# A quantising factor formed as the lesser of two numbers, one copy of the last unit moved to VectorE, and no fillers ahead of the last turning

## The edit

The factor by which a row is multiplied before rounding was 127 r / max(m r, eps), with m the largest magnitude and r the reciprocal root of the mean square. It is now min(127 / m, 127 r / eps): the reciprocal of m needs no r, and r comes scaled already because the mean square is multiplied by a constant. The value max(m r, eps), which the later rescaling needs, is formed as a separate step (`D6` and `D20`), which stands behind the multiplications in most places of VectorE's list. For unit 3 the second turned piece (two chunks of 128 columns and one of 64 rows) is copied by VectorE, ahead of `2D25`, and the 15 fillers ahead of `3D24` are taken out, with the two waits in them. The lists for VectorE differ in units 0 to 2 only in where D6, D20 and a few neighbours stand. Cut to its core:

```diff
 "DVE"
-    3C6 2D20 2D21 2D26 3C7 2D22 2D27 3C10 3D0 3D3 3D4 3D5 3D6 3D7 1D23 3D8 3D9 1D25 2D23 3D10 3D12 3D13 3D14
-    3D15 3D16 3D17 3D28 3D18 3D19 3D20 3D21 3D22 3D26 3D23 3D27 2D25 3D25
+    1D26 1D22 2D14 2D15 3C4 2D17 2D28 0D25 2D18 1D27 2D19 3C6 2D21 2D26 3C7 2D22 2D27 3C10 3D0 3D3 3D4 3D5 3D7 1D20
+    1D23 3D8 3D6 3D9 1D25 2D20 2D23 3D10 3D12 3D13 3D14 3D15 3D16 3D17 3D28 3D18 3D19 3D21 3D22 3D26 3D27 3D20 3D23
+    3D24 2D25 3D25
...
 "PE"
-    3W4 3W5 0D25 3C6 3C7 3C9 3C8 1D24 3W6 2D24 3W7 1D25 3W8 3D11 3D12 3D14 2D25 3W9 3W10 3W11 3W12 3W13 3W20 3W21 3W22 3W23 3W24 3W25 3W26 3W27 3W28 3W29
-    3D24
-    3D25
+    3D11 3D12 3D14 2D25 3D24 3D25
...
+    STEP = QUANT_EPS / 127.0, QUANT_EPS / (127.0 * ROOT)
...
-                                24: [(hbt_copied, u, 1)], 25: [(xo_ready, u, 0)]}[k]}[stage]()
+                               24: [(hbt_copied, u, 1)] if u < NU - 1 else [(hbt_copied, u, 0), (hbt_last, 0, 0)], 25: [(xo_ready, u, 0)]}[k]}[stage]()
...
-                    act.activation(qv[p][:, piece], hid[p][:, piece], ACT.Square,
+                    act.activation(qv[p][:, piece], hid[p][:, piece], ACT.Square, scale=STEP[1],
                                    accum_out=rs[p][:, 1, half:half + 1]).then_inc(ss_ready.sem, 1)
                 if k == 24:
                     for i, (a, b) in enumerate(((0, HA), (HA, HK - 1))):
+                        if u == NU - 1 and i == 1:
+                            break
...
             def quantise(which, u, step, src, scratch, dst, ready):
-                dve.wait_ge(chain.sem, last[u])
+                if step != 2:
+                    dve.wait_ge(chain.sem, last[u])
                 if step == 0:
-                    ins = dve.tensor_scalar(c[4], c[3], c[2], QUANT_EPS / (1.0, ROOT)[which], ALU.mult, ALU.max)
+                    ins = dve.reciprocal(c[5], c[3])
                 if step == 1:
-                    ins = dve.reciprocal(c[5], c[4])
+                    ins = dve.scalar_tensor_tensor(c[5], c[5], 127.0, c[2], ALU.mult, ALU.min)
                 if step == 2:
-                    ins = dve.scalar_tensor_tensor(c[5], c[5], 127.0, c[2], ALU.mult, ALU.mult)
+                    scaled[u] = chain.mark(dve.tensor_scalar(c[4], c[3], c[2], 127.0, ALU.mult, ALU.max))
+                    return
...
                 if 4 <= k <= 8:
-                    if k == 4:
+                    if k == 5:
                         dve.wait_ge(d_rs.sem, d_rs.at(u))
...
-                    if k == 18:
+                    if k == 19:
                         dve.wait_ge(rms_ready.sem, rms_ready.at(u))
...
+                if k == 24:
+                    n = HK - 1 - HA
+                    src = score_buffer(u, "D", 24)[:, 1, 0:HA * P // 2].bitcast(BF16)
+                    dve.wait_ge(hbt_ready.sem, hbt_ready.at(u, 1))
+                    dve.tensor_copy(hbT[p][:, HA:HK - 1, :].rearrange("p a b -> p (a b)"), src[:, 0:n * P])
+                    dve.tensor_copy(hbT[p][0:HR, HK - 1, :], src[0:HR, n * P:(n + 1) * P]).then_inc(hbt_last.sem, 1)
...
             def keep_warm(u, k):
-                if u > 0 and k == 20:
-                    pe.wait_ge(hc_ready.sem, hc_ready.at(u, 1))
-                if u > 0 and k == 26:
-                    pe.wait_ge(rms_ready.sem, rms_ready.at(u))
...
                         if u == NU - 1 and c == HA:
-                            pe.wait_ge(hbt_copied.sem, hbt_copied.at(u, 1))
+                            pe.wait_ge(hbt_last.sem, 1)
```

More of the change, by code:

```diff
@@ L68 @@
     "DVE": """
[L69 to L78, removed]
@@ L79 @@
-    3C6 2D20 2D21 2D26 3C7 2D22 2D27 3C10 3D0 3D3 3D4 3D5 3D6 3D7 1D23 3D8 3D9 1D25 2D23 3D10 3D12 3D13 3D14
-    3D15 3D16 3D17 3D28 3D18 3D19 3D20 3D21 3D22 3D26 3D23 3D27 2D25 3D25
+    0A0 0I1 0A1 0A2 0I0 0A3 0I4 0O1 1A0 1A2 0I3 0I5 1A1 0H0 1A3 0H1 2A0 0H2 0H3 0H4 0H5 0H6 0H7 0I2 2A2 0M0 2A1 3A0
+    2A3 1H0 1H1 1H2 1H3 0F0 0Q0 0R0 1H4 1H5 0R1 1H6 1H7 0R2 1M0 0R4 2H0 2H1 3A2 0R5 0E0 0R6 0Y0 0E1 0Y1 0S0 0Q3 0E2
+    0Y2 0E3 2H2 2H3 0Y3 2H4 2H5 3A1 0E4 0Y4 2H6 2H7 0E5 3A3 0Y5 2M0 0E6 0Y6 0Q4 0Q5 0E7 0Y7 0E8 0Y8 1F0 0J0 0C0 1R0
@@ new lines @@
+    0C1 1R1 0C4 1R2 1R4 3H0 3H1 1E0 0C6 1Y0 1R5 1R6 1E1 1Y1 0C7 1E2 1Y2 2F0 1E3 1Y3 3H2 3H3 0C9 2R0 1E4 0C10 1Y4 1E5
+    2R1 3H4 1Y5 3H5 0D0 1E6 0D3 1Y6 3H6 3H7 1E7 0D4 1Y7 0D5 0D6 0D9 2R2 0D7 0D8 3M0 1E8 1Y8 2R4 0D12 2E0 2Y0 0D10 0D14
+    0D13 0D15 2R5 2E1 2R6 2Y1 2E2 0D16 2Y2 1J0 0D28 1C0 2E3 2Y3 2E4 2Y4 1C1 1C4 2E5 2Y5 2E6 2Y6 0D17 1C6 3F0 3R0 3R1
+    1C7 2E7 2Y7 2E8 2Y8 3R2 1C9 3R4 3R5 3R6 3E0 3E1 3Y0 3Y1 0D18 2J0 0D19 0D21 0D26 0D22 0D27 3E2 3Y2 3E3 3Y3 2C0 1C10
+    2C1 3E4 3Y4 3E5 3Y5 1D0 2C4 3E6 3Y6 0D20 0D23 1D3 1D4 2C6 1D5 1D7 1D8 1D6 1D9 2C7 2C9 3E7 3Y7 1D10 2C10 2D0 2D3
@@ L81 @@
+    3E8 1D12 3Y8 1D13 2D4 2D5 1D14 1D15 1D16 2D7 2D6 2D9 2D8 1D17 1D28 2D10 3J0 1D18 3C0 1D19 2D12 3C1 2D13 1D21 2D16
+    1D26 1D22 2D14 2D15 3C4 2D17 2D28 0D25 2D18 1D27 2D19 3C6 2D21 2D26 3C7 2D22 2D27 3C10 3D0 3D3 3D4 3D5 3D7 1D20
+    1D23 3D8 3D6 3D9 1D25 2D20 2D23 3D10 3D12 3D13 3D14 3D15 3D16 3D17 3D28 3D18 3D19 3D21 3D22 3D26 3D27 3D20 3D23
+    3D24 2D25 3D25
     """,
     "PE": """
-    0K0 0W0 0W1 0O0 0O1 0H0 0C2 0H2 1C2 0H4 0H6 1K0 0W2 0W3 0W4 0W5 0M0 0W6 0X0 0W7 0W8 0W9 0W10 0X2 0V0 0X4 0V1
@@ L84 @@
[L84 to L88, removed]
@@ L89 @@
-    2Z0 3X4 2E4 2T3 2Z1 3V1 3X6 2E5 1C3 3V2 3V3 2Z2 2T4 1C4 2E6 2Z3 2Z4 1C6 2T5 3C2 1C7 2Z5 2T6 2E7 2E8 3R1 2Z6
-    2T7 3R3 2T8 3E0 3E1 2Z7 2Z8 3T0 3T1 3E2 3E3 3Z0 3T2 1C10 0D24 3T3 3E4 3E5 2C3 3Z1 3T4 2C4 3E6 3Z2 3T5 2C6
-    3E7 2C7 3T6 1D11 3Z3 2C10 1D12 3E8 1D14 3Z4 3T7 3Z5 3T8 3Z6 3Z7 3Z8 2D11 2D12 3W0 3W1 3C3 2D14 3C4 3W2 3W3
-    3W4 3W5 0D25 3C6 3C7 3C9 3C8 1D24 3W6 2D24 3W7 1D25 3W8 3D11 3D12 3D14 2D25 3W9 3W10 3W11 3W12 3W13 3W20 3W21 3W22 3W23 3W24 3W25 3W26 3W27 3W28 3W29
-    3D24
@@ L94 @@
-    3D25
+    0K0 0W0 0W1 0O0 0O1 0H0 0C2 0H2 1C2 0H4 0H6 1K0 0W2 0W3 0W4 0W5 0M0 0W6 0X0 0W7 0W8 0W9 0W10 0X2 0V0 0X4 0V1 0X6
+    0W11 0V2 1H0 0V3 1H2 0W12 0G0 0W13 2K0 0W14 1H4 0W15 0W16 0W17 0W18 0W19 0W20 1H6 0W21 0R1 0R3 1M0 2H0 0E0 0E1 1X0
+    0T0 0W22 0W23 0S0 0T1 1X2 1V0 0E2 1X4 0E3 0T2 0Z0 2H2 0Z1 0E4 2H4 0T3 0Z2 0E5 2H6 0Z3 0T4 1V1 0E6 2M0 1V2 1X6 0T5
+    0Z4 0Z5 2X0 1V3 0T6 0E7 2X2 0E8 0T7 2V0 0Z6 2X4 0T8 0Z7 0Z8 2V1 2X6 2V2 0C3 1R1 0C4 1R3 2V3 3H0 1E0 1E1 0C6 2C2
+    1T0 0C7 1E2 1T1 1Z0 1E3 1T2 1Z1 3H2 1E4 1T3 3K0 1E5 0C10 1Z2 3H4 1T4 1Z3 1E6 2R1 1T5 1Z4 3H6 1E7 1T6 1Z5 1E8 2R3
@@ new lines @@
+    3M0 1T7 1Z6 0D11 2E0 0D12 0D14 1T8 1Z7 2E1 3X0 2T0 1Z8 2E2 2T1 3X2 3V0 2E3 2T2 2Z0 3X4 2E4 2T3 2Z1 3V1 3X6 2E5 1C3
+    3V2 3V3 2Z2 2T4 1C4 2E6 2Z3 2Z4 1C6 2T5 3C2 1C7 2Z5 2T6 2E7 2E8 3R1 2Z6 2T7 3R3 2T8 3E0 3E1 2Z7 2Z8 3T0 3T1 3E2
+    3E3 3Z0 3T2 1C10 0D24 3T3 3E4 3E5 2C3 3Z1 3T4 2C4 3E6 3Z2 3T5 2C6 3E7 2C7 3T6 1D11 3Z3 2C10 1D12 3E8 1D14 3Z4 3T7
+    3Z5 3T8 3Z6 3Z7 3Z8 2D11 2D12 3W0 3W1 3C3 2D14 3C4 3W2 3W3 3W4 3W5 0D25 3C6 3C7 3C9 3C8 1D24 3W6 2D24 3W7 1D25 3W8
+    3D11 3D12 3D14 2D25 3D24 3D25
@@ L402, in program @@
         hbt_copied = sig("hbt_copied", 2)
+        hbt_last = sig("hbt_last")
         dn_ready = sig("dn_ready")
@@ L1024, in quantise @@
                     last[u] = chain.mark(ins)
-                    if step == 0:
-                        scaled[u] = last[u]
                 else:
@@ L1036, in last_block @@
                     chain.done(dve.bn_aggr(d_mv[:, :], d_st[:, :]))
-                    dve.tensor_scalar(d_ve[p][:, :], d_mv[:, 1:2], 1.0 + RMS_EPS, LN_EPS * RMS_EPS,
-                                      ALU.mult, ALU.add).then_inc(d_var.sem, 1)
+                    dve.tensor_scalar(d_ve[p][:, :], d_mv[:, 1:2], (1.0 + RMS_EPS) * STEP[0] ** 2,
+                                      LN_EPS * RMS_EPS * STEP[0] ** 2, ALU.mult, ALU.add).then_inc(d_var.sem, 1)
                     last[u] = chain.mark(dve.tensor_scalar(w[p][:, :], xr[u][:, :], d_mv[:, 0:1], None, ALU.subtract))
@@ L1050, in last_block @@
                     dve.wait_ge(chain.sem, scaled[u])
-                    dve.tensor_scalar(c[6], c[4], 0.5 / 127.0, wmean[:, 0:1], ALU.mult, ALU.mult)\
+                    dve.tensor_scalar(c[6], c[4], 0.5 / 127.0 * STEP[0], wmean[:, 0:1], ALU.mult, ALU.mult)\
                        .then_inc(gate_scale.sem, 1)
-                    both_scaled[u] = chain.mark(dve.tensor_scalar(c[7], c[4], 1.0 / (127.0 * ROOT), wmean[:, 1:2],
+                    both_scaled[u] = chain.mark(dve.tensor_scalar(c[7], c[4], STEP[0] / (127.0 * ROOT), wmean[:, 1:2],
                                                                   ALU.mult, ALU.mult))
@@ L1081, in last_block @@
                     dve.wait_ge(ss_ready.sem, ss_ready.at(u, 1))
-                    dve.scalar_tensor_tensor(column(1, u, 7), column(1, u, 0), RMS_EPS, column(1, u, 1), ALU.add, ALU.add)\
+                    dve.scalar_tensor_tensor(column(1, u, 7), column(1, u, 0), RMS_EPS * STEP[1] ** 2, column(1, u, 1), ALU.add, ALU.add)\
                        .then_inc(ms_ready.sem, 1)
                 if k in (18, 19, 20, 21, 22, 26, 27):
```

(6 more changed lines are left out.)

## The program it belongs to

```python
def _rmsnorm(x, eps=1e-06):
    return x * jax.lax.rsqrt(jnp.mean(x * x, axis=-1, keepdims=True) + eps)

def _act_quant(x):
    scale = 127.0 / jnp.clip(jnp.max(jnp.abs(x), axis=-1, keepdims=True), EPS)   # EPS = 1e-5
    return jnp.clip(jnp.round(x * scale), -128, 127) / scale

def _bitlinear(x, w):
    xn = _rmsnorm(x)
    xq = _ste(xn, _act_quant(xn))
    wq = _ste(w, _weight_quant(w))
    return jnp.einsum('bsd,hd->bsh', xq, wq)
gate = jax.nn.silu(_bitlinear(x, w1))
up = _bitlinear(x, w2)
return _bitlinear(gate * up, w3)          # 256 -> 704 -> 256
```

## Baseline

| | |
|---|---|
| median of 3 runs (lowest to highest) | 226.13 us (225.25 to 226.17) |
| the profiled execution's own time | 224.6 us |
| its span, slowest core (core 0) | 222.6 us |
| spans of the eight cores | 219.6 to 222.6 us |
| busy: TensorE, VectorE, ScalarE, GpSimd | 87%, 74%, 50%, 17% of the span |
| chain of waits, by engine | PE 50%, DVE 27%, issue 5%, DMA 5%, SPq 5%, ACT 5%, POOL 1% |

### Profiler output for the unedited kernel

The page is one execution under the profiler, slowest core; times in us unless marked ns, Lnnn a source line. Parts: engine busy times, 40 slices in busy tenths (PEclk is TensorE's granted clock), DMA queues, the critical chain, the costliest instruction groups (busy, mean ns, idle before and its releaser), DMA issues.

```text
span 222.6 us, 3967 instructions; the slowest of 8 cores (219.6 to 222.6 us)
## 1 busy us (share of the span) xinstructions
PE 193.4 (87%) x1384; PEld 138.6 (62%) x1384; DVE 164.4 (74%) x450; ACT 111.4 (50%) x232; POOL 38.4 (17%) x43
## 2 busy tenths in 40 slices
PE   1768699966899999979989999999999999977784
PEld 0645574454657765646767777666867777854562
DVE  4896940299884996487899996624788779999873
ACT  3556458731778138666652345845542433533341
POOL 7428744580000000020000100000000010110100
PEclk9965555699679999999999999999999999999999
DMA  6999999568500002250100000001000000000001
GB/s 116 253 286 324 271 245 201 162 141 264 178 27 0 0 0 82 58 133 8 42 0 1 0 9 0 1 3 30 18 3 0 1 0 4 0 0 24 0 27 47
DMA packets 10139, 16.46 MB, mean 74 GB/s; under 512 B 2024, under 2 KB 7560, under 8 KB 9864
## 3 DMA queue, kind: packets, MB, share of 16 engines
q1 hardware_dynamic: 8856, 14.64, 23.8%
q10 hardware_dynamic: 1264, 1.57, 3.1%
HBM read 12.44 MB, written 2.88 MB: 69 GB/s over the span
## 4 chain that ended last, share of the span: by engine, by line
PE 50%; DVE 27%; issue 5%; DMA 5%; SPq 5%; ACT 5%; POOL 1%; ACTq 0%; DVEq 0%
PE GU L1287 15%; DVE mneg L862 9%; PE Y L1307 8%; PE OD L1238 6%; SPq L524 4%; DVE taken L894 3%; PE S L1214 3%; PE GU L1295 2%; DMA proj<-in_w_proj 2%; PE GU L1319 2%; DVE work L955 2%; DMA taken<-od_sb 2%; PE OD L1136 2%; PE S L1391 2%; ACT kmask L725 1%
## 5 line engine op out<-in xcount | busy, mean ns | idle before, releaser
L1287 PE MATMUL GU<-wgu_h,yT_split 128*128 128x512 f32 (+1 forms) x144 | 53.2, 418 | 0.3
L1307 PE MATMUL Y<-wd,work 128*128 128x256 f32 x136 | 35.1, 385 | 0.1
L862 DVE TENSOR_REDUCE mneg<-S 128x4 f32<-128x1024 f32 x27 | 32.1, 1219 | 2.4 <-PE S L1184 2.3
L1287 PEld LDWEIGHTS GU<-wgu_h,yT_split 128*128 128x128 f32 x144 | 27.6, 196 | 9.7 <-issue 2.4
L645 ACT ACTIVATE E<-S 128x1024 f32<-128x1024 f32 x30 | 29.7, 1026 | 7.5 <-PE S L1214 5.3
L1287 PE MATMUL GU<-wgu_l,yT_split 128*128 128x512 f32 (+1 forms) x72 | 28.3, 393 | 0.0
L1307 PEld LDWEIGHTS Y<-wd,work 128*128 128x128 f32 x136 | 23.9, 191 | 4.1 <-issue 0.8
L682 ACT ACTIVATE work<-GU 128x256 f32<-128x256 f32 (+1 forms) x36 | 13.4, 373 | 24.2 <-PE GU L1287 24.2
L939 DVE SCALAR_TENSOR_TENSOR work<-work,GU 128x256 f32<-128x256 f32 (+1 forms) x36 | 14.5, 402 | 12.6 <-ACT work L682 12.5
L691 ACT COPY work<-GU 128x256 f32<-128x256 f32 (+1 forms) x36 | 12.9, 362 | 21.1 <-PE GU L1295 20.7
L569 POOL TENSOR_TENSOR wgu_l<-late,wgu_h 128x1024 fp32r<-128x1024 f32 (+1 forms) x9 | 19.9, 2238 | 10.4 <-ACT wgu_h L605 10.4
(11 more groups left out here) (206 smaller groups left out, 327.3 us busy)
## 6 DMA issues: line engine op xcount, KB each, us to landing
late<-in_w_gu SPq DMA_DIRECT2D x8, 512.0 KB, 7.1
wd<-in_w_d SPq DMA_DIRECT2D x1, 2176.0 KB, 12.6
aug<-rows SPq DMA_DIRECT2D x8, 192.0 KB
late<-in_w SPq DMA_DIRECT2D x1, 1408.0 KB, 7.9
rows<-xs SPq DMA_DIRECT2D x4, 256.0 KB, 5.2
aug<-rows ACTq DMA_DIRECT2D x4, 192.0 KB
taken<-od_sb SPq DMA_DIRECT2D x24, 32.0 KB, 1.9
late<-in_w SPq DMA_DIRECT2D x1, 640.0 KB, 7.5
```

Source lines behind the costliest of these rows:

```text
L862: dve.tensor_reduce(dst, score_buffer(u, "H", k)[:, :, :].rearrange("p v (c l) -> p v c l", c=2), AX.X, ALU.max, negate=True).then_inc(s1_ ...
L1287: ins = pe.matmul(GU[m % 2][:, 0:width], b[:, c, :], a[:, at:at + width], start=(i == 0), stop=(i == len(parts) - 1))
L1307: ins = pe.matmul(Y[:, 0:L], hT[m % 3][:, i * P:(i + 1) * P], wd[:, e, :], start=(e == 0), stop=(e == NX - 1))
```

## Forecast, written ahead of the run

TensorE (87% busy) was taken as the limit through most of the kernel, the last unit's chain at the end. Products 0.6 us sooner and perhaps 0.1 from stage D's input: 0.6 to 0.7, 226.13 to about 225.5 us, range 224.6 to 226.7.

## On the chip

The edit cost 0.81% of the run time.

The changed kernel took 227.68 us (median of 4 runs, 227.43 to 227.97) against 226.12 us of the kernel before (4 runs, 225.25 to 226.17): ratio 1.0081, 95% interval 1.005 to 1.0113. It is slower by 0.8%; the interval excludes 1. The profiled execution took 227.63 us, with spans of 220.9 to 225.8 us; core 7 is the slowest.

What follows compares the result with a forecast made beforehand.

Steps and rivals of the forecast that it cites:

- The new factor: Last unit's end: reciprocal done before GpSimd's result, so the first multiplication starts near 216.19 instead of 216.63, 0.44 us earlier.
- The fillers held the first turning back by 0.3 us: Last unit's turning: filler passes ran until 218.01, first piece ready about 217.45, turning some 0.3 us late; removal frees only the first copy.
- The failed step: Last unit's end: with VectorE copying the second piece, the last three products start near 218.65, about 0.6 us sooner.
- VectorE's two copies of the second piece: Last unit's end: VectorE's copies start when that piece is turned, near 218.1, estimated at 0.5 us for both.
- The clock: Last turning and product: if idle TensorE's clock falls, 1.0 to 1.5 us more, about 226.7; slower by over 0.5%: 0.10.
- the new steps of stage D only shift small VectorE operations there; I count nothing for them: Through most of the kernel, where TensorE is the limit: the new steps were counted as costing nothing.
- Stage D's input saves perhaps another 0.1 us: Stage D's input: a further saving of perhaps 0.1 us, on top of the earlier last products.
- The forecast gain of 0.6 us at the end: Last unit's chain: the last three products start about 0.6 us sooner, through the earlier factor and VectorE's side-by-side copies.

## Review

### Why the prediction was wrong

The forecast was 225.5 us, slightly faster, with a range up to 226.7 us; the time was 227.68. The main cause, two thirds of the loss, is the end of the last unit: from the start of GpSimd's last power to the end of VectorE's last operation the kernel before takes 5.04 us and the changed one 6.10 (median of the cores). Of these 1.06 us, 0.50 are a later start of the last six products, which waited for VectorE to read unit 2's result out of the PSUM buffer they write into, and 0.56 are their longer run at a granted clock of 0.5. The rest is 0.45 us in units 0 to 2.

- **The new factor: right, and 0.08 us too large.** The forecast was that the first multiplication comes 0.44 us earlier, as the reciprocal no longer waits for GpSimd. It came 0.86 us after the power's start instead of 1.22: 0.36 us earlier. The reciprocal ended only together with the power (218.16 and 218.15 us), and the small step that reads it began 0.11 us later.
- **The fillers held the first turning back by 0.3 us: right, and beside the point.** Without them alone, the old kernel turned the first piece 0.24 us earlier and still ended 0.51 us later.
- **The failed step: "The last three products then start near 218.65, about 0.6 us sooner", and that unit 2's result may wait behind the copies because "its store still goes ahead of the last one".** Only the store was looked at. Unit 2's last operation also reads a PSUM buffer, and the last six products write into it: there are two such buffers, used in turn, and unit 2's product, unit 3's turning and unit 3's product take the first, the second and the first again. As VectorE worked off the copies and only then that read (220.90 to 221.37), all six products started at 221.42, not only the last three, 0.5 us later after the power than before the change. With the read put back ahead of the copies alone the products started 0.97 us sooner and the end took 5.13 us instead of 6.10; the ratio to the old kernel was 1.0037 (1.0009 to 1.0065) instead of 1.0081 (1.005 to 1.0113). The Trainium skill, page "Perfetto Trace Analysis", section "Matmuls", says that independent groups of matmuls should rotate through PSUM banks, so that the emptying of one overlaps the next group's products; this trace agrees from the other side, since with two buffers and the emptying 1.17 us later the products stood still for it.
- **VectorE's two copies of the second piece: right in size.** They took 0.42 us (220.56 to 220.98) where 0.5 was estimated, and the products waited for what stood behind them.
- **The clock: named as the way to slower, with 0.10 for any slowdown over 0.5%, and taken as unlikely.** It happened on all eight cores. TensorE did nothing from unit 2's product to the last turning, 2.3 to 2.8 us, and the granted clock stood at 0.5 of full speed (1.2 instead of 2.4 GHz) in the last products, which took 1.57 us. Putting the fillers back alone left the products' start unchanged, brought them to 0.93 us and the end to 5.48 us instead of 6.10. The size was put too high (1.0 to 1.5 us; added to 225.5 that is up to 227.0 us, beyond the range given): it is 0.62 us in this pair and 0.51 in the kernel before with and without its fillers, because little but the products and the second piece's transposes lies on the chain. With the read ahead of the copies it is only 0.19 us (5.13 us without fillers, 4.94 with), as the fillers then hold the products' start back by 0.46. The Trainium skill, page "TensorE: Matmul & The Clock Gate", section "Loop structure matters more than you think", says of a loop with a long wait for a DMA ahead of every matmul that TensorE goes cold. Here the wait was for VectorE, and the trace shows the same: a granted clock of 1.00 in the products with fillers and of 0.50 without.
- **"the new steps of stage D only shift small VectorE operations there; I count nothing for them": wrong by 0.45 us.** The number of operations is the same, but the step that forms max(m r, eps) now stood directly ahead of the rescaling step that reads it. That pair takes 0.31 us from start to start where independent small operations follow at about 0.1, and TensorE waited for the quantised input behind it: its turning began 0.26 us later within unit 0's stage D and 0.17 us within unit 2's, on all cores. With VectorE's steps of units 0 to 2 back in their old places both were gone: unit 0 to unit 1 took 56.5 us again instead of 56.8, unit 2 to unit 3 18.23 instead of 18.40. The Trainium skill, page "VectorE: DVE Perf Modes", section "Rules for kernel authors", advises to minimise the number of operations and not the semaphores in a chain; for these 128x1 operations the measurement differs, as the place of a wait changed the time at an equal number.
- **"Stage D's input saves perhaps another 0.1 us": it saved nothing.** From the start of unit 3's stage D to GpSimd's last power it took 8.17 us, as before. The shorter factor was eaten by a step of unit 1 that the new list put between unit 3's two quantising passes. With the old places the stretch took 7.93, so the saving there is 0.25 us.

The forecast gain of 0.6 us at the end is in no run. The kernel with the read ahead of the copies, the fillers back and the old places, the factor and VectorE's copy kept, started its products 3.42 us after the power, where the kernel before has 3.43, because the fillers held the first turning back. Its end took 4.94 us instead of 5.04, and unit 3's input 0.25 us less. It measured 225.37 us against 225.92, ratio 0.9975 (0.9951 to 1.0). Without the fillers, and the read ahead of the copies, the products did start 0.47 us sooner than in the kernel before, but at half the clock. The costs of the read (0.97 us alone) and of the clock (0.62 alone) do not add up: both undone give 1.16 us, since fillers and factor compete for the same stretch.

What stays open: whether fewer fillers would keep the clock and let the first piece be turned at once. It wasn't tried.

### What to carry to other kernels

Before an operation is moved behind another in an engine's list, write down everything that it releases, the PSUM or SBUF buffer as well as the result, and find in the lists who takes that buffer next. Fillers ahead of a short last product are part of its speed: judge them by the duration of that product (0.93 us with them, 1.57 without) and by how long they hold up the work behind them (up to 0.75 us here). Count a small VectorE operation by where its reader stands: here a reader directly behind it started 0.31 us after it, and one independent of it about 0.1.

### What the runs showed of the hardware

Within unit 3's stage D the eight cores agree to 0.02 us at an equal clock, but they enter stage D far apart: unit 0's began between 120.2 and 123.3 us in the profile before and between 120.1 and 124.7 in the one after, with the granted clock at 0.5 in different stretches of the first 60 us. This scatter of 3 to 5 us is larger than the whole effect, so a change of 1 us is seen more surely in stretches of each core than in the time of the slowest. The clock can also fall late and on some cores only. In the changed kernel core 7 was granted 0.5 already from 214 to 216 us, behind a stretch of 2 us with TensorE busy for 1.10, and from the start of unit 3's stage D to the last power it took 0.2 us longer for it. With only unit 2's last operation moved back, the clock fell to between 0.5 and 0.6 on core 1 from 208 to 212 us, and six cores lost 0.3 to 0.5 us in the last units, each in a stretch that the move does not touch. VectorE's copy of 128x256 bf16 out of PSUM took 0.29 us, where ScalarE's took 0.37 in the kernel before.
